# A cross network with its first layer's products split into high and low parts

## The chip, the cores and the metric

One core of a Trainium2 chip runs the whole kernel in one launch. The metric is device time in microseconds (us), the median of several runs. The engines are TensorE (PE for its matmuls, PEld for its weight loads), VectorE (DVE), ScalarE (ACT), GpSimd (POOL) and SyncE (SP, which here only issues DMAs).

## What is computed

512 rows each look up 39 table rows of 16 numbers (x0, float32). A cross network of three layers with 128 maps each follows, and a small MLP on top:

```
z   = einsum('bfd,bgd->bfgd', x0, xk).reshape(b, f * g, d)
cur = einsum('bpd,pm->bmd', z, W)
xk  = cur
...
result = sum(concatenate(outs, axis=1), axis=-1)
h = maximum(concatenate([result, dense]) @ W_top1 + b_top1, 0)
h = maximum(h @ W_top2 + b_top2, 0)
y = h @ W_top3
```

## The kernel before

**Groups and row tiles.** The 512 rows are 16 groups of 32 rows. 8 rows by 16 numbers fill 128 partitions, so there are 64 row tiles T, four to a group, and 16 to a chunk of 128 rows. The text below writes T mod 4 where the place of a row tile in its group matters.

**Layer 1** (one pass for a group, 512 columns) multiplies pairs of features. Pairs that differ by the same cyclic shift are joined, and all pairs lie in seven tiles of pairs, k = 0 to 6, of 117 partitions (the last two have 78). `spread` on SyncE (line 288) brings shifted copies of x0 into `pairs` and `factor` by DMA. VectorE multiplies tiles 0, 1 and 3 in place (line 871), GpSimd tiles 2, 4, 5 and 6 (line 366). TensorE then adds seven plain float32 matmuls into `l1bank` (line 478). `LAYER1_IN` (line 82) says in which row tile: for group g and T0 = 4(g - 1) it is tile 0 in T0 - 1, tiles 1 and 2 in T0, tiles 3 and 4 in T0 + 1, tiles 5 and 6 in T0 + 2. So T mod 4 = 3 has one matmul of layer 1, and T mod 4 = 0, 1, 2 have two. GpSimd's own products (`PPAIRS_IN`, line 84) come after its fold of the row tile before: tile 2 in T mod 4 = 3, tile 4 in 0, tiles 5 and 6 in 1.

**Layer 2** is the bulk. In each row tile TensorE goes through ten groups of features, q = 0 to 9 (four features, 512 columns; three in the last). Each is three products of high and low parts of the operands, declared float32r (lines 519 to 521), into one of five banks of PSUM in turn (`ybank`). Group q waits until the bank of group q - 5 is read (lines 508 to 511). ScalarE reads six of the groups (`ACT_Q` = 0, 2, 3, 5, 6, 8) into a ring of three `prod` buffers (line 709). VectorE reads the other four by eight steps that run in the order of `STEPS` (line 55): steps 0 and 1 read groups 1 and 4, step 2 adds the products of groups 2 and 3, step 3 adds that of 5, step 4 reads group 7, step 5 adds group 6, step 6 reads group 9, step 7 adds group 8 (lines 919 and 925). GpSimd folds the two sums of a row tile in three adds (lines 374 to 381) while the next row tile runs.

**The slot.** After group 8 and ahead of group 9 TensorE runs `slot(T)` (line 525): first layer 1 of that row tile, then parts of layer 3 and of the MLP for the chunk before, transposes, and one product for layer 3 (line 495). All engines run their queue in order, and every wait is a semaphore ahead of the instruction that needs it. In most chunks the last two row tiles and the first of the next have no work of layer 3 in their slots; they are called the turn of a chunk below.

Of the kernel before, what the change touches and what calls it, by code (L numbers as in the profile page):

```python
# [22 lines left out]
SPT = 3  # L23
# [40 lines left out]
PAIRS1_BEFORE = {(2, 4): [0, 1, 2], (2, 6): [3], (3, 3): [4, 5, 6]}  # L64


LAYER1_IN = {2: (1, [0, 1, 2]), 3: (1, [3, 4, 5, 6])}
VPAIRS_IN = {}
PPAIRS_IN = {}
for group in range(2, NGROUPS):  # L70
    T0 = GT * (group - 1)
    if group == 2:
        LAYER1_IN.update({T0 + 1: (group, [0, 1, 2]), T0 + 2: (group, [3, 4, 5, 6])})
        VPAIRS_IN.update({T0: (group, [0, 1]), T0 + 1: (group, [3])})
        PPAIRS_IN.update({T0: (group, [2]), T0 + 1: (group, [4, 5, 6])})
        continue
    if group == 3:
        LAYER1_IN.update({T0: (group, [0, 1]), T0 + 1: (group, [2, 3]), T0 + 2: (group, [4, 5, 6])})
        VPAIRS_IN.update({T0 - 1: (group, [0, 1]), T0: (group, [3])})
        PPAIRS_IN.update({T0 - 1: (group, [2]), T0: (group, [4, 5, 6])})  # L80
        continue
    LAYER1_IN.update({T0 - 1: (group, [0]), T0: (group, [1, 2]), T0 + 1: (group, [3, 4]), T0 + 2: (group, [5, 6])})
    VPAIRS_IN.update({T0 - 2: (group, [0]), T0 - 1: (group, [1]), T0: (group, [3])})
    PPAIRS_IN.update({T0 - 2: (group, [2]), T0 - 1: (group, [4]), T0: (group, [5, 6])})
LAST_L1 = {T: group for T, (group, ks) in LAYER1_IN.items() if ks[-1] == NK - 1}
X0P_IN = {2: 1}
X0P_IN.update({GT * (group - 1) + 1: group for group in range(2, NGROUPS)})
# [38 lines left out]
def build(nc, t):  # L126
# [3 lines left out]
    with ctx:  # L130
        def sb(name, shape, dt=fp32):
            return ctx.enter_context(nc.sbuf_tensor(name, shape, dt))

        def sem(name):
            return ctx.enter_context(nc.semaphore(name))
# [1 line left out]
        unit_ids = sb("unit_ids", [128, 2, UNIT_GATHERS], i32)  # L137
        unit_row_ids = sb("unit_row_ids", [128, UNIT_GATHERS], i32)
        ids = sb("ids", [128, NGROUPS, FPL], i32)
        row_ids = sb("row_ids", [128, (NGROUPS - 1) * FPL], i32)  # L140
        rows = sb("rows", [128, 2, FPL, D])
        unit_rows = sb("unit_rows", [128, UNIT_GATHERS, D])
        x0per = sb("x0per", [128, 2, GB, D])
        factor = sb("factor", [SPT * F0, 2, 512])
        pairs = sb("pairs", [SPT * F0, 2, NK, 512])
        x0pos = sb("x0pos", [128, 2, GT, FP])
# [15 lines left out]
        sum1 = sb("sum1", [M, NCH, CH])  # L162
        sum2 = sb("sum2", [M, CH])
        s3 = sb("s3", [M, CH])
        denseT = sb("denseT", [D, B])
        wt1 = sb("wt1", [128, 3, 512])
        wt1d = sb("wt1d", [D, 512])
        bt1 = sb("bt1", [128, 4])
        wt2 = sb("wt2", [128, 4, 256])
        bt2 = sb("bt2", [128, 2])  # L170
        wt3 = sb("wt3", [128, 2])
        h1 = sb("h1", [128, 4, CH])
        h2 = sb("h2", [128, 2, CH])
        y = sb("y", [1, B])
        ident = sb("ident", [128, 128])
        shift = sb("shift", [128, PER])
        shift_factor = sb("shift_factor", [128, SPT * F0])
        rowmask = sb("rowmask", [128, TB])

        ybank = [ctx.enter_context(nc.psum_tensor(f"ybank{i}", [128, 512], fp32)) for i in range(RING)]  # L180
# [22 lines left out]
        x0pos_ready = sem("x0pos_ready")  # L203
        w2h_ready, w2l_ready = sem("w2h_ready"), sem("w2l_ready")
        l1_full, l1_drained = sem("l1_full"), sem("l1_drained")
        x1h_ready, x1_ready = sem("x1h_ready"), sem("x1_ready")
        y_ready = sem("y_ready")
        prod_ready = sem("prod_ready")
# [28 lines left out]
        def multiplied(group, k):  # L237

            if group < UNIT_GROUPS:
                return vpairs_ready, (group + 1) * NK + k + 1  # L240
            if k in VPAIRS:
                return vpairs_ready, (UNIT_GROUPS + 1) * NK + (group - 2) * len(VPAIRS) + VPAIRS.index(k) + 1
            return ppairs_ready, (group - 2) * len(PPAIRS) + PPAIRS.index(k) + 1

        def gram_rows(c):

# [4 lines left out]
        def _(sp):  # L251
# [69 lines left out]
            spread(3)  # L321
            sp.dma_start(w3[:], t["f2"].rearrange("(f g) m -> g f m", g=M)).then_inc(w3_in, 16)
            sp.dma_start(wt1[:], t["wt1"][0:384, :].rearrange("(k p) n -> p k n", p=128)).then_inc(top_in, 16)
            sp.dma_start(wt1d[:], t["wt1"][384:400, :]).then_inc(top_in, 16)
            sp.dma_start(wt2[:], t["wt2"].rearrange("(k p) n -> p k n", p=128)).then_inc(top_in, 16)
            sp.dma_start(bt1[:], t["bt1"]).then_inc(top_in, 16)
            sp.dma_start(bt2[:], t["bt2"]).then_inc(top_in, 16)
            sp.dma_start(wt3[:], t["wt3"]).then_inc(top_in, 16)
            sp.dma_start(denseT[:], t["denseT"]).then_inc(top_in, 16)
            for group in range(2, NGROUPS):  # L330
                diagonal(group)
                if group + 2 < NGROUPS:
                    spread(group + 2)
            sp.wait_ge(aux_drained, mlp3_use(NCH - 1) + 1)
            sp.dma_start(t["out"].rearrange("b o -> o b"), y[:]).then_inc(out_done, 16)
            sp.wait_ge(out_done, 16)

        @block.gpsimd
        def _(pool):
# [9 lines left out]
            def gather(group, ks):  # L349
                p = group % 2  # L350
                if group >= 3 and 0 in ks:
                    pool.wait_ge(bounced[p], by_parity(group - 2, 16))
                for k in ks:
                    at = (group - 1) * FPL + k
                    nc.gpsimd.indirect_dma_start(  # L355
                        rows[:, p, k, :], None, t["table"],
                        bass.IndirectOffsetOnAxis(ap=row_ids[:, at:at + 1].bitcast(u32), axis=0)
                        ).then_inc(rows_in[p], 16)

            def multiply_pairs(group, ks):  # L360
# [54 lines left out]
        def _(pe):  # L415
# [18 lines left out]
            def unit0():  # L434


                n = UNITS[0][1] * D
                x0 = x0per[:, 0, 0:n // D, :].rearrange("p b d -> p (b d)")
                pe.wait_ge(unit_in[0], 16)
                nc.tensor.matmul(ybank[-1][0:SPT * F0, 0:n], shift_factor[:], x0, start=True, stop=True  # L440
                                 ).then_inc(shifted_full, 1)
                for k in range(NK):
                    nc.tensor.matmul(ybank[k // 2][0:SPT * F0, k % 2 * n:(k % 2 + 1) * n],
                                     shift[:, k:k + SPT * F0], x0, start=True, stop=True).then_inc(shifted_full, 1)
                x0_transposed(0, range(0, n // 128)).then_inc(x0p_full, 1)
                for k in range(NK):
                    m = PAIR_ROWS[k]
                    pe.wait_ge(vpairs_ready, k + 1)
                    last = nc.tensor.matmul(l1bank[:, 0:n], w1[0:m, k, :], pairs[0:m, 0, k, 0:n],
                                            start=(k == 0), stop=(k == NK - 1))  # L450
                last.then_inc(l1_full, 1)
# [19 lines left out]
            def layer1(group, ks):  # L471
                p = group % 2
                if ks[0] == 0:
                    pe.wait_ge(l1_drained, after_group(group - 1))
                for k in ks:
                    n = PAIR_ROWS[k]
                    pe.wait_ge(*multiplied(group, k))
                    last = nc.tensor.matmul(l1bank[:], w1[0:n, k, :], pairs[0:n, p, k, :],  # L478
                                            start=(k == 0), stop=(k == NK - 1))
                if ks[-1] == NK - 1:  # L480
                    last.then_inc(l1_full, 1)
# [156 lines left out]
        def _(act):  # L638
# [58 lines left out]
            def tile(T):  # L697
                group, i = T // GT, T % GT
                p = group % 2
                if group == 0:  # L700
                    act.wait_ge(x0pos_ready, unit_of(T) + 1)
                elif i == 0:
                    act.wait_ge(x0pos_ready, after_group(group))
                for n, q in enumerate(ACT_Q):
                    ahead = NSTEPS if n >= PRODS else 0
                    act.wait_ge(acc_step, T * NSTEPS + (ahead + step_of(ACT_Q[(n - PRODS) % NA]) + 1))
                    act.wait_ge(y_ready, T * NQ + (q + 1))
                    for j, f in enumerate(GROUPS[q]):
                        done = nc.scalar.activation(prod[:, n % PRODS, j * M:(j + 1) * M],  # L709
                                                    ybank[q % RING][:, j * M:(j + 1) * M], ACT.Copy,  # L710
                                                    scale=x0pos[:, p, i, f:f + 1])
                    done.then_inc(prod_ready, 1)
                    if q == SLOT_AFTER:
                        slot(T)

            def slot(T):
                c, tt = T // TPC, T % TPC
# [77 lines left out]
        def _(dve):  # L795
# [11 lines left out]
            for j, start in enumerate(FACTOR_START):  # L807
                nc.vector.tensor_copy(shift_factor[:, j * F0:(j + 1) * F0], shift[:, start:start + F0]
                                      ).then_inc(shift_step, 1)
            dve.wait_ge(ids_in, 16)  # L810
            nc.vector.tensor_tensor(row_ids[:].rearrange("p (g k) -> p g k", k=FPL), ids[:, 0:NGROUPS - 1, :],
                                    ids[:, NGROUPS - 1:NGROUPS, :].broadcast_to([128, NGROUPS - 1, FPL]),
                                    ALU.add).then_inc(group_ids_step, 1)
            dve.wait_ge(w1_step, 1)
# [50 lines left out]
            def multiply_pairs(group, ks):  # L865
                p = group % 2
                dve.wait_ge(factor_in[p], from_unit1(group, 16 * SPT))
                for k in ks:
# [2 lines left out]
                    nc.vector.tensor_tensor(pairs[0:n, p, k, :], pairs[0:n, p, k, :], factor[0:n, p, :],  # L871
                                            ALU.mult).then_inc(vpairs_ready, 1)

            def layer1(group):
                p = group % 2
                dve.wait_ge(x1h_ready, after_group(group))
# [7 lines left out]
            def tile(T):  # L884
# [15 lines left out]
                for n, (kind, used) in enumerate(STEPS):  # L900
                    if T == UNIT1_IN and n == UNIT1_BEFORE:
                        unit1_pairs()
                    if T == UNIT1_IN and n == SIDE_BEFORE:
                        unit_layer1(1)
                    if (T, n) in PAIRS1_BEFORE:
                        multiply_pairs(1, PAIRS1_BEFORE[T, n])
                    if n == SIDE_BEFORE and T in VPAIRS_IN:
# [116 lines left out]
```

## Time and profile before

| what | value |
|---|---|
| median of 3 runs | 665.82 us (665.31 to 668.77) |
| the profiled execution | 667.09 us |
| its span, first to last instruction | 665.4 us |
| mean granted TensorE clock | 1.000 (2.4 GHz) |
| TensorE matmuls busy | 644.2 us, 97% of the span |
| TensorE's share of the chain that ended last | 89% |
| VectorE, ScalarE, GpSimd busy | 522.2, 489.2 and 435.5 us |

The trace belongs to the profiled execution, so its instructions are measured against 667.09 us. Busy time counts an engine's instructions, not its waits; matmuls are pipelined, and a record is longer than the distance to the next one, which is what counts for a stream.

### The profile page before, as it was taken

How to read it: one execution, taken by the hardware profiler on the slowest of the kernel's cores; microseconds unless marked ns; L12 is line 12 of the kernel's file. 1: busy time of each engine (PE TensorE's matmuls, PEld its weight loads, DVE VectorE, ACT ScalarE, POOL GpSimd, SP SyncE). 2: the span in 40 equal slices, each digit the busy share in tenths (PEclk: the TensorE clock that was granted, in tenths of full speed). 3: DMA queues.
4: the chain of work that ended last, by engine and by line, in shares of the span. 5: the costliest groups of instructions: out<-in, count | busy, mean ns of one | idle time of the engine just before them, and what ended most of it. 6: DMA issues, size and time to landing. Idle time of an engine off the chain costs nothing.

```text
span 665.4 us, 10944 instructions
## 1 busy us (share of the span) xinstructions
PE 644.2 (97%) x2896; PEld 493.7 (74%) x2896; DVE 522.2 (78%) x1332; ACT 489.2 (74%) x1677; POOL 435.5 (65%) x416
## 2 busy tenths in 40 slices
PE   4989989999999999999999999999999999999997
PEld 1666757777777777777777787778777777778876
DVE  3798979797978879787886978877896887887770
ACT  1666868887878768777886867877886777788871
POOL 7785887979787667757777775866778672342210
DMA  4544367322314040321405032140412314000000
GB/s 116 146 124 127 73 169 208 87 60 46 101 30 117 13 135 1 87 60 28 120 6 140 2 90 58 27 120 4 123 23 52 95 26 118 1 6 1 2 0 1
DMA packets 64909, 45.64 MB, mean 69 GB/s; under 512 B 36438, under 2 KB 47648, under 8 KB 64847
## 3 DMA queue, kind: packets, MB, share of 16 engines
q1 hardware_dynamic: 54335, 40.25, 22.4%
q0 software_dynamic: 5120, 1.32, 2.2%
q10 hardware_dynamic: 5391, 3.37, 1.8%
q8 instruction: 23, 0.38, 0.2%
q14 instruction: 40, 0.32, 0.2%
HBM read 38.47 MB, written 5.22 MB: 66 GB/s over the span
## 4 chain that ended last, share of the span: by engine, by line
PE 89%; DVE 3%; POOL 3%; ACT 2%; issue 1%; DMA 1%; ACTq 0%; DVEq 0%; POOLq 0%
PE ybank L519 20%; PE ybank L521 20%; PE ybank L520 19%; PE l1bank L478 13%; PE gbank L495 5%; PE aux L567 5%; DVE scaled L919 1%; ACT prod L709 1%; PE aux L594 1%; POOL rows L355 1%; PE gbank L607 1%; PE gbank L424 1%; POOL pairs L366 1%; DMA prod<-in_w1b 1%; DVE added L925 1%
## 5 line engine op out<-in xcount | busy, mean ns | idle before, releaser
L709 ACT ACTIVATE prod<-ybank,x0pos 128x128 f32<-128x128 f32 x1536 | 415.7, 381 | 69.2 <-PE ybank L521 40.0
L519 PE MATMUL ybank<-w2h,x1h 128*128 128x512 f32 (+1 forms) x640 | 262.7, 411 | 2.0 <-DVE x1l L850 1.2
L919 DVE SCALAR_TENSOR_TENSOR scaled<-ybank,x0pos,scaled 128x128 f32<-128x128 f32 x704 | 199.2, 344 | 80.4 <-PE ybank L521 79.8
L521 PE MATMUL ybank<-w2h,x1l 128*128 128x512 f32 (+1 forms) x640 | 247.1, 386 | 0.0
L520 PE MATMUL ybank<-w2l,x1h 128*128 128x512 f32 (+1 forms) x640 | 246.6, 385 | 0.0
L355 POOL DMA_INDIRECT rows<-in_table,row_ids x150 | 177.6, 1184 | 38.8 <-issue 34.1
L374 POOL TENSOR_TENSOR both<-scaled,added 128x512 f32<-128x512 f32 x63 | 82.2, 1305 | 151.2 <-DVE added L925 150.9
L925 DVE TENSOR_TENSOR added<-prod,added 128x512 f32<-128x512 f32 x192 | 141.7, 738 | 7.0 <-ACT prod L709 5.8
L519 PEld LDWEIGHTS ybank<-w2h,x1h 128*128 128x128 f32 x640 | 120.4, 188 | 33.1 <-DVE scaled L919 5.0
L520 PEld LDWEIGHTS ybank<-w2l,x1h 128*128 128x128 f32 x640 | 120.3, 188 | 25.3
L521 PEld LDWEIGHTS ybank<-w2h,x1l 128*128 128x128 f32 x640 | 120.1, 188 | 23.2
L478 PE MATMUL l1bank<-pairs,w 117*128 117x512 f32 (+1 forms) x210 | 99.8, 593 | 2.5 <-POOL pairs L366 1.7
L919 DVE SCALAR_TENSOR_TENSOR scaled<-ybank,x0pos,prod 128x128 f32<-128x128 f32 x256 | 72.0, 345 | 19.5 <-ACT prod L709 13.1
L366 POOL TENSOR_TENSOR pairs<-pairs,factor 117x512 f32<-117x512 f32 (+1 forms) x56 | 82.6, 1486 | 0.0
L925 DVE TENSOR_TENSOR added<-prod 128x512 f32<-128x512 f32 x64 | 67.0, 1046 | 0.0
L694 ACT COPY gram<-gbank 128x320 f32<-128x320 f32 x64 | 47.4, 741 | 25.8 <-PE gbank L495 25.8
L478 PEld LDWEIGHTS l1bank<-pairs,w 117*128 117x128 f32 (+1 forms) x210 | 39.4, 189 | 31.9 <-issue 23.3
L376 POOL TENSOR_TENSOR both<-both 128x256 f32<-128x256 f32 x63 | 47.0, 746 | 4.9
L567 PEld LDWEIGHTS aux<-gram,w 128*128 128x128 f32 x312 | 38.7, 192 | 12.8 <-issue 11.5
L495 PE MATMUL gbank<-x0diag,x 128*128 128x320 f32 x128 | 47.1, 449 | 0.5 <-DVE x L941 0.5
L567 PE MATMUL aux<-gram,w 128*128 128x128 f32 x312 | 39.0, 275 | 0.8 <-ACT gram L694 0.8
L381 POOL TENSOR_TENSOR x<-both 128x128 f32<-128x128 f32 x63 | 35.4, 561 | 4.9
(77 smaller groups left out, 237.9 us busy)
## 6 DMA issues: line engine op xcount, KB each, us to landing
pairs<-x0t SPq DMA_DIRECT2D x90, 234.0 KB
x0t<-x0per SPq DMA_DIRECT2D x45, 78.0 KB
factor<-x0t SPq DMA_DIRECT2D x45, 78.0 KB
gram<-in_f ACTq DMA_DIRECT2D x3, 832.0 KB, 7.3
rows<-in_table,row_ids POOLq DMA_INDIRECT x150
pairs<-x0t SPq DMA_DIRECT2D x15, 156.0 KB
x0diag<-x0pos SPq DMA_DIRECT2D x120, 10.0 KB
bounce<-rows SPq DMA_DIRECT2D x15, 80.0 KB, 1.6
```

The source lines that it names most:

```text
L355: nc.gpsimd.indirect_dma_start(rows[:, p, k, :], None, t["table"], bass.IndirectOffsetOnAxis(ap=row_ids[:, at:at + 1].bitcast(u32), axis=0 ...
L366: nc.gpsimd.tensor_tensor(pairs[0:n, p, k, :], pairs[0:n, p, k, :], factor[0:n, p, :], ALU.mult).then_inc(ppairs_ready, 1)
L374: nc.gpsimd.tensor_tensor(both[:], scaled[:, slot, :], added[:, slot, :], ALU.add).then_inc(joined, 1)
L478: last = nc.tensor.matmul(l1bank[:], w1[0:n, k, :], pairs[0:n, p, k, :], start=(k == 0), stop=(k == NK - 1))
L495: nc.tensor.matmul(gbank[:, 0:TB * FP], x2[:, i, :], x0diag[:, group % 2, i, :, :].rearrange("p r f -> p (r f)"), start=True, stop=True).t ...
L519: nc.tensor.matmul(out, x1h[:, p, pos], high, start=True, stop=False)
L520: nc.tensor.matmul(out, x1h[:, p, pos], low, start=False, stop=False)
L521: nc.tensor.matmul(out, x1l[:, p, pos], high, start=False, stop=True).then_inc(y_ready, 1)
L567: last = nc.tensor.matmul(out, w3[:, f, :], right, start=(f == 0), stop=(f == F0 - 1))
L709: done = nc.scalar.activation(prod[:, n % PRODS, j * M:(j + 1) * M], ybank[q % RING][:, j * M:(j + 1) * M], ACT.Copy, scale=x0pos[:, p, i, ...
L919: last = nc.vector.scalar_tensor_tensor(out=scaled[:, slot, cols], in0=ybank[q % RING][:, cols], scalar=x0pos[:, p, i, f:f + 1], in1=start ...
L925: last = nc.vector.tensor_tensor(added[:, slot, :], terms[0], terms[1] if len(terms) > 1 else added[:, slot, :], ALU.add)
```

## The change

Layer 1's tiles of pairs 0, 2, 4 and 6 of groups 4 to 15 (48 matmuls) are no longer multiplied in plain float32. ScalarE copies the tile into `split_h` as float32r (`high`), VectorE subtracts that from the tile into `split_l` (`low`), and TensorE adds three float32r products (high weights by high part, low weights by high part, high weights by low part). Both copies have one buffer each. The weights `w1` are split once, in row tile 6. `high` stands ahead of ScalarE's third group (q = 3) and `low` ahead of VectorE's step 3, in the same row tile in whose slot the products run.

To make room, small tiles share memory: the row ids overwrite `ids`, `wt1d`, `denseT` and `y` lie in unused partitions of `x0per` (their loads wait for unit 0's shifts), and what only the start uses lies in `h1` and `h2`.

```diff
+SPLIT_FROM, SPLIT = 4, [0, 2, 4, 6]
+HIGH_BEFORE, LOW_BEFORE = 2, 3
+W1_SPLIT_IN = 6
...
+SPLIT_IN = {T: (group, k) for T, (group, ks) in LAYER1_IN.items() for k in ks if group >= SPLIT_FROM and k in SPLIT}
...
-        row_ids = sb("row_ids", [128, (NGROUPS - 1) * FPL], i32)
...
+        beside = x0per[:].rearrange("p a b d -> p (a b d)")
+        wt1d, denseT, y = beside[64:64 + D, 0:512], beside[64:64 + D, 512:512 + B], beside[96:97, 0:B]
...
+        split_h = sb("split_h", [SPT * F0, 512], fp32r)
+        split_l = sb("split_l", [SPT * F0, 512], fp32r)
+        w1h = sb("w1h", [SPT * F0, len(SPLIT), M], fp32r)
+        w1l = sb("w1l", [SPT * F0, len(SPLIT), M], fp32r)
...
+            sp.wait_ge(shifted_full, NK + 1)
+            sp.dma_start(wt1d, t["wt1"][384:400, :]).then_inc(top_in, 16)
...
                 for k in ks:
                     n = PAIR_ROWS[k]
+                    if group >= SPLIT_FROM and k in SPLIT:
+                        i = SPLIT.index(k)
+                        pe.wait_ge(w1l_ready, 1)
+                        pe.wait_ge(split_low, split_index(group, k) + 1)
+                        nc.tensor.matmul(l1bank[:], w1h[0:n, i, :], split_h[0:n, :], start=(k == 0), stop=False)
+                        nc.tensor.matmul(l1bank[:], w1l[0:n, i, :], split_h[0:n, :], start=False, stop=False)
+                        last = nc.tensor.matmul(l1bank[:], w1h[0:n, i, :], split_l[0:n, :],
+                                                start=False, stop=(k == NK - 1))
+
+                        if k < NK - 1:
+                            last.then_inc(split_used, 1)
+                        continue
...
                 for n, q in enumerate(ACT_Q):
+                    if n == HIGH_BEFORE and T == W1_SPLIT_IN:
+                        nc.scalar.copy(w1h[:], w1[:, ::2, :]).then_inc(w1h_ready, 1)
+                    if n == HIGH_BEFORE and T in SPLIT_IN:
+                        high(*SPLIT_IN[T])
...
+            def high(group, k):
+                n = PAIR_ROWS[k]
+                before_split(act, group, k)
+                act.wait_ge(*multiplied(group, k))
+                nc.scalar.copy(split_h[0:n, :], pairs[0:n, group % 2, k, :]).then_inc(split_high, 1)
...
+            def low(group, k):
+
+                n = PAIR_ROWS[k]
+                dve.wait_ge(split_high, split_index(group, k) + 1)
+                nc.vector.tensor_tensor(split_l[0:n, :], pairs[0:n, group % 2, k, :], split_h[0:n, :].bitcast(fp32),
+                                        ALU.subtract).then_inc(split_low, 1)
+
...
+                    if n == LOW_BEFORE and T == W1_SPLIT_IN:
+                        dve.wait_ge(w1h_ready, 1)
+                        nc.vector.tensor_tensor(w1l[:], w1[:, ::2, :], w1h[:].bitcast(fp32), ALU.subtract
+                                                ).then_inc(w1l_ready, 1)
+                    if n == LOW_BEFORE and T in SPLIT_IN:
+                        low(*SPLIT_IN[T])
```

`before_split` makes `high` wait until the products of the split before it have been run.

## Rows read from the trace of the kernel before

**Rows 1.** The page's first part: busy time, share of the span, instructions
```profile
span 665.4 us, 10944 instructions
...
PE 644.2 (97%) x2896; PEld 493.7 (74%) x2896; DVE 522.2 (78%) x1332; ACT 489.2 (74%) x1677; POOL 435.5 (65%) x416
```
**Rows 2.** Windows, row tile T = 39: length; busy PE, PEld, DVE, ACT, POOL; clock; DMA
```profile
405.00:414.23 9.23, 9.23 (x46) 7.39 (x45) 8.89 (x22) 7.25 (x26) 5.94 (x6) 1.00 0.04 5
```
**Rows 3.** Timeline of TensorE in T = 39 (start us, length us, instruction)
```profile
410.51 0.39 PE L519 MATMUL ybank<-w2h,x1h 128*128 128x512 f32 x1
...
411.19 1.02 PE L478 MATMUL l1bank<-pairs,w 117*128 117x512 f32 x2
412.05 1.28 PE L567 MATMUL aux<-gram,w 128*128 128x128 f32 x10
```
**Rows 4.** Groups by line, shapes apart: weight loads, ScalarE's and VectorE's nearest operations
```profile
L520 PEld LDWEIGHTS ybank<-w2l,x1h 128*128 128x128 f32 x640 | 120.3, 188 | 25.3
...
L690 ACT CAST x1h<-l1bank 128x512 fp32r<-128x512 f32 x15 | 8.8, 585 | 10.0 <-PE l1bank L478 10.0
...
L871 DVE TENSOR_TENSOR pairs<-pairs,factor 117x512 f32<-117x512 f32 x48 | 32.4, 685 | 0.0
```
**Rows 5.** Timeline of T = 39: ScalarE, GpSimd and VectorE ahead of the slot
```profile
407.34 3.20 ACT L709 ACTIVATE prod<-ybank,x0pos 128x128 f32<-128x128 f32 x12 [0.24 <-PE ybank L521]
...
409.42 1.29 POOL L366 TENSOR_TENSOR pairs<-pairs,factor 117x512 f32<-117x512 f32 x1
...
410.04 1.22 DVE L925 TENSOR_TENSOR added<-prod 128x512 f32<-128x512 f32 x1
411.29 0.69 DVE L925 TENSOR_TENSOR added<-prod,added 128x512 f32<-128x512 f32 x1
```
**Rows 6.** Timeline about 84 us: TensorE waits for GpSimd ahead of layer 1
```profile
83.69 1.26 POOL L366 TENSOR_TENSOR pairs<-pairs,factor 117x512 f32<-117x512 f32 x1
...
85.01 1.12 PE L478 MATMUL l1bank<-pairs,w 117*128 117x512 f32 x2 [1.52 <-POOL pairs L366]
```
**Rows 7.** Timeline of T = 37: GpSimd, VectorE and TensorE
```profile
388.74 2.96 POOL L366 TENSOR_TENSOR pairs<-pairs,factor 117x512 f32<-117x512 f32 x2
...
389.06 1.51 DVE L925 TENSOR_TENSOR added<-prod 128x512 f32<-128x512 f32 x1
390.61 1.64 DVE L925 TENSOR_TENSOR added<-prod,added 128x512 f32<-128x512 f32 x1
...
390.47 1.88 PE L478 MATMUL l1bank<-pairs,w 117*128 117x512 f32 x4
```
**Rows 8.** Timeline of T = 1: VectorE and GpSimd in turn
```profile
37.47 1.83 DVE L925 TENSOR_TENSOR added<-prod 128x512 f32<-128x512 f32 x1
39.23 0.94 DVE L843 TENSOR_TENSOR pairs<-pairs,factor 117x256 f32<-117x256 f32 x1
...
38.82 1.06 POOL L376 TENSOR_TENSOR both<-both 128x256 f32<-128x256 f32 x1
```
**Rows 9.** Timeline of T = 36: VectorE and TensorE
```profile
379.01 1.51 DVE L925 TENSOR_TENSOR added<-prod 128x512 f32<-128x512 f32 x1
...
380.42 1.88 PE L478 MATMUL l1bank<-pairs,w 117*128 117x512 f32 x4
```
**Rows 10.** Timeline of T = 30: VectorE and TensorE
```profile
323.06 0.68 DVE L925 TENSOR_TENSOR added<-prod 128x512 f32<-128x512 f32 x1
...
324.47 1.88 PE L478 MATMUL l1bank<-pairs,w 117*128 117x512 f32 x4
```
**Rows 11.** Timeline of T = 32, the turn of a chunk: VectorE and GpSimd
```profile
340.14 0.68 DVE L925 TENSOR_TENSOR added<-prod 128x512 f32<-128x512 f32 x1
341.03 0.69 DVE L925 TENSOR_TENSOR added<-prod,added 128x512 f32<-128x512 f32 x1 [0.21 <-ACT prod L709]
...
340.14 1.00 POOL L381 TENSOR_TENSOR x<-both 128x128 f32<-128x128 f32 x1
341.10 1.75 POOL L366 TENSOR_TENSOR pairs<-pairs,factor 117x512 f32<-117x512 f32 x1
```

More of the change, by code:

```diff
@@ L139, in build @@
         ids = sb("ids", [128, NGROUPS, FPL], i32)
-        row_ids = sb("row_ids", [128, (NGROUPS - 1) * FPL], i32)
         rows = sb("rows", [128, 2, FPL, D])
-        unit_rows = sb("unit_rows", [128, UNIT_GATHERS, D])
         x0per = sb("x0per", [128, 2, GB, D])
+        beside = x0per[:].rearrange("p a b d -> p (a b d)")
+        wt1d, denseT, y = beside[64:64 + D, 0:512], beside[64:64 + D, 512:512 + B], beside[96:97, 0:B]
         factor = sb("factor", [SPT * F0, 2, 512])
@@ L164, in build @@
         s3 = sb("s3", [M, CH])
-        denseT = sb("denseT", [D, B])
         wt1 = sb("wt1", [128, 3, 512])
-        wt1d = sb("wt1d", [D, 512])
         bt1 = sb("bt1", [128, 4])
@@ L173, in build @@
         h2 = sb("h2", [128, 2, CH])
-        y = sb("y", [1, B])
+        at_start = h1[:].rearrange("p k b -> p (k b)")
+        shift, shift_factor = at_start[:, 0:PER], at_start[:, PER:PER + SPT * F0]
+        unit_rows = h2[:].rearrange("p k b -> p (k b)")[:, 0:UNIT_GATHERS * D].rearrange("p (k d) -> p k d", d=D)
+        split_h = sb("split_h", [SPT * F0, 512], fp32r)
+        split_l = sb("split_l", [SPT * F0, 512], fp32r)
+        w1h = sb("w1h", [SPT * F0, len(SPLIT), M], fp32r)
+        w1l = sb("w1l", [SPT * F0, len(SPLIT), M], fp32r)
         ident = sb("ident", [128, 128])
-        shift = sb("shift", [128, PER])
-        shift_factor = sb("shift_factor", [128, SPT * F0])
         rowmask = sb("rowmask", [128, TB])
@@ L205, in build @@
         l1_full, l1_drained = sem("l1_full"), sem("l1_drained")
+        split_high, split_low, split_used = sem("split_high"), sem("split_low"), sem("split_used")
+        w1h_ready, w1l_ready = sem("w1h_ready"), sem("w1l_ready")
         x1h_ready, x1_ready = sem("x1h_ready"), sem("x1_ready")
@@ L243, in multiplied, with split_index @@
             return ppairs_ready, (group - 2) * len(PPAIRS) + PPAIRS.index(k) + 1
+        def split_index(group, k):
+            return (group - SPLIT_FROM) * len(SPLIT) + SPLIT.index(k)
         def gram_rows(c):
@@ L323, in _ @@
             sp.dma_start(wt1[:], t["wt1"][0:384, :].rearrange("(k p) n -> p k n", p=128)).then_inc(top_in, 16)
-            sp.dma_start(wt1d[:], t["wt1"][384:400, :]).then_inc(top_in, 16)
+            sp.wait_ge(shifted_full, NK + 1)
+            sp.dma_start(wt1d, t["wt1"][384:400, :]).then_inc(top_in, 16)
             sp.dma_start(wt2[:], t["wt2"].rearrange("(k p) n -> p k n", p=128)).then_inc(top_in, 16)
@@ L328, in _ @@
             sp.dma_start(wt3[:], t["wt3"]).then_inc(top_in, 16)
-            sp.dma_start(denseT[:], t["denseT"]).then_inc(top_in, 16)
+            sp.dma_start(denseT, t["denseT"]).then_inc(top_in, 16)
             for group in range(2, NGROUPS):
@@ L334, in _ @@
             sp.wait_ge(aux_drained, mlp3_use(NCH - 1) + 1)
-            sp.dma_start(t["out"].rearrange("b o -> o b"), y[:]).then_inc(out_done, 16)
+            sp.dma_start(t["out"].rearrange("b o -> o b"), y).then_inc(out_done, 16)
             sp.wait_ge(out_done, 16)
@@ L353, in gather @@
                 for k in ks:
-                    at = (group - 1) * FPL + k
                     nc.gpsimd.indirect_dma_start(
                         rows[:, p, k, :], None, t["table"],
-                        bass.IndirectOffsetOnAxis(ap=row_ids[:, at:at + 1].bitcast(u32), axis=0)
+                        bass.IndirectOffsetOnAxis(ap=ids[:, group - 1, k:k + 1].bitcast(u32), axis=0)
                         ).then_inc(rows_in[p], 16)
@@ L439, in unit0 @@
                 pe.wait_ge(unit_in[0], 16)
-                nc.tensor.matmul(ybank[-1][0:SPT * F0, 0:n], shift_factor[:], x0, start=True, stop=True
+                nc.tensor.matmul(ybank[-1][0:SPT * F0, 0:n], shift_factor, x0, start=True, stop=True
                                  ).then_inc(shifted_full, 1)
@@ L714, in tile, with before_split @@
                         slot(T)
+            def before_split(engine, group, k):
+                n = split_index(group, k)
+                if n % len(SPLIT):
+                    engine.wait_ge(split_used, n - n // len(SPLIT))
+                elif n:
+                    engine.wait_ge(l1_full, after_group(group - 1))
+            def high(group, k):
[3 more added lines that the diff above has]
+                nc.scalar.copy(split_h[0:n, :], pairs[0:n, group % 2, k, :]).then_inc(split_high, 1)
             def slot(T):
@@ L810, in _ @@
             dve.wait_ge(ids_in, 16)
-            nc.vector.tensor_tensor(row_ids[:].rearrange("p (g k) -> p g k", k=FPL), ids[:, 0:NGROUPS - 1, :],
+            nc.vector.tensor_tensor(ids[:, 0:NGROUPS - 1, :], ids[:, 0:NGROUPS - 1, :],
                                     ids[:, NGROUPS - 1:NGROUPS, :].broadcast_to([128, NGROUPS - 1, FPL]),
```

## The prediction

> **What bounds the kernel now.** I read the page's busy times first, then windows as long as one row tile, then the timeline of one tile, engine by engine. TensorE is busy for 644.2 of 665.4 us, and in row tile T = 39 for all of its 9.23 us, at the full clock (1.00); VectorE works 8.89 us of that tile, ScalarE 7.25 [rows 1, 2]. So TensorE's stream is the time: what shortens the stream is won, and what makes it wait is lost, both in full. The other engines matter where TensorE waits for them.
>
> **What the split saves.** In the stream the distance to the next matmul counts, not the length of a record. Three float32r products of group 8 run from 410.51 to 411.19, which is 0.68 us or 0.227 each. One plain float32 matmul of layer 1 makes two records and runs from 411.19 to 412.05, which is 0.86 us [rows 3]. Three split products have the shape of the former (117 rows in place of 128), so each split saves 0.18 us, and 48 of them (4 in each of groups 4 to 15) save **8.6 us**. The third weight load of a split is taken at nothing: float32r products 0.227 us apart already carry a load of 0.188 us each [rows 3, 4].
>
> A rule of the Trainium skill speaks against that. Its page "TensorE: Matmul & The Clock Gate", in the section on packing small matmuls, states that a weight load overlaps a running matmul only when the two use different row groups. By the rule one load more in each of 48 splits would cost 9.0 us, the whole saving; the trace disagrees, since two loads and products that follow each other on all 128 rows take 0.227 us each.
>
> **What ScalarE adds.** 48 copies of 117x512. The nearest row is its copy of the same width from PSUM, 0.585 us [rows 4]; twelve products in 3.20 us show 0.255 us from one to the next, so 0.12 us of a record lie beside the next one and the product of group 3 moves back by about 0.47 us. It ends today at 409.52 (eighth of those twelve), and VectorE's step 2 begins at 410.04 [rows 5], 0.5 us later: the copy just fits. The bank that ScalarE then frees is wanted for group 8 at 410.51 [rows 3], 1.0 us after 409.52, so the ring doesn't stop TensorE either. Bounds: nothing, or 0.1 us a tile; I take nothing. The pairs that the copy waits for were multiplied a row tile earlier.
>
> **What VectorE adds, and who waits for it.** 48 subtractions of 117x512, two inputs in SBUF like the pair product of 0.685 us [rows 4]. VectorE has room for them in long tiles, and behind them stand its steps 3 to 7, whose banks TensorE wants only after the slot. What is new is a wait at the head of TensorE's slot: the split products stand in order behind `split_low`, ahead of all of layer 3, the product for the gram and group 9. So the question is when `low` ends against when TensorE gets there. `low` comes right after step 2, which is where step 3 stands today; its end can be read from today's rows. When TensorE does wait, it restarts late: GpSimd's product ended at 84.95, the matmul's record began at 85.01, and two records took 1.12 us where two took 1.02 without a wait [rows 3, 6]. That is 0.06 + 0.10 = 0.16 us.
>
> By the tile of pairs:
>
> - **Tile 0** (T mod 4 = 3; T = 39 stands for all twelve). It is the only matmul of layer 1 in its slot, so TensorE is there at 411.19 [rows 3]. Step 2 is issued at 410.04 and ends only at 411.26: it takes 1.22 us, because GpSimd's product of 409.42 to 410.71 holds it up; step 3, free of that, takes 0.69 [rows 5]. `low` can start about 0.08 us ahead of the end of step 2 and ends at 411.87. TensorE restarts as if at 412.03, which is **0.84 us** late, twelve times: **10.1 us**. Without the hold-up step 2 would end at 410.77, `low` at 411.38, and the wait would be 0.35 us: 4.2 us.
> - **Tile 4** (T mod 4 = 1). Tile 3 runs ahead of it in the slot, so TensorE gets there at 390.47 + 0.86 = 391.33. Here GpSimd has two products in a row, and they hold up step 2 (1.51 us, to 390.57) and again step 3 (1.64 us, to 392.25) [rows 7]. `low` takes step 3's place and ends at 392.25; TensorE is 392.25 + 0.16 - 391.33 = **1.08 us** late. The trace has this pattern in eight of the twelve tiles: **8.6 us**. Can `low` slip in ahead of GpSimd's second product, since it follows step 2 without a gap? Row tile 1 shows that case: a sum of VectorE held up until 39.30, the next VectorE product issued at 39.23 without waiting for it, and GpSimd's operation, issued at 38.82, went in between; the VectorE product took 0.94 us [rows 8]. The one that has waited goes next.
> - **Tile 2** (T mod 4 = 0). TensorE gets there at 380.42 + 0.86 = 381.28; step 2 ends at 380.52 [rows 9], `low` 0.60 later at 381.12. Nothing, at most 0.1 us.
> - **Tile 6** (T mod 4 = 2). GpSimd only gathers then. Step 2 starts at 323.06 plus 0.33 (the copy on ScalarE now ends after it), `low` ends at 324.67, and TensorE gets there at 324.47 + 0.86 = 325.33 [rows 10]. Nothing.
> - **Tiles 2 and 4 at the turn of a chunk**, four each, are not held up today: GpSimd's fold comes later there, and its product of 341.10 itself waits for step 3 (1.75 us in place of 1.29) [rows 5, 11]. With step 2 later by 0.33 us, `low` is issued 0.60 after it at 341.07, and the product of 341.10 is due at the same time. If that goes first, it ends at 342.39 and `low` some 0.55 us later, as step 2 does behind a product in T = 39 (410.71 to 411.26); TensorE gets there 2.27 us after step 2's present start, as in T = 36, at 342.41. It is then 342.94 + 0.16 - 342.41 = 0.7 us late; in tile 4, where two products can come ahead, about 1 us more; if `low` is first, nothing. I take 0.7 for all eight: **5.6 us**, with 0 and 9.6 as bounds.
>
> Nothing is late next: where TensorE waits 0.8 us, VectorE and ScalarE gain more room than `low` (0.69) and the copy (0.47) take. Without these waits VectorE would have 0.34 us left in T = 39 [rows 2] and `low` would make it late for the next row tile.
>
> **At no cost:** the weights' split in row tile 6 (one copy and one subtraction of the size above, 1.3 us if nothing covered them); the ids added in place; the shared memory, whose one new wait on SyncE stands for shifts done before SyncE gets that far, ahead of loads that are needed at row tile 16.
>
> **Sum.** -8.6 + 10.1 + 8.6 + 5.6 = +15.7 us. Against the profiled execution of 667.09 us that is 682.8; that one is 1.27 us above the median of 665.82, so I put **681.5 us**. With the bounds of the turns: 675.9 to 685.5.
>
> **The rivals.**
> 1. *`low` gets in ahead of GpSimd* in tile 4. It then ends at 391.18 and costs nothing there, as in tile 2: -8.6 + 10.1 = +1.5, 667.3 us, up to 672 with the turns. Against it: rows 8. For it: `low` waits for no result of step 2, and that one case is early in the run.
> 2. *The other side: GpSimd moves out of the way.* If its products no longer coincide with step 2 or `low`, tile 0 waits 0.35 us and the rest nothing: -8.6 + 4.2, **661.4 us**; with no wait at all 657.2. The place is GpSimd's product of 409.42: it would have to end ahead of 410.04 or start after 411.3. The point from which it decides is a mean wait of 0.18 us per split. Against it: GpSimd's fold starts from the end of the row tile before, which moves along with the stream.
> 3. *The weight loads show*: 48 x 0.188 = 9.0 us more, 690.5 us. Against it: 0.227 us per product with its load [rows 3, 4].
>
> That the change doesn't run as float32r can be left out: its tiles are declared as those of line 519.
>
> **How the numbers follow.** The forecast has 0.58: its largest terms stand on records that repeat from group to group. Rival 1 has 0.20, rival 2 has 0.17, rival 3 has 0.05. About 0.5% (3.3 us) is what a measurement of this kernel can tell from no change. Faster: 0.14 from rival 2. Same: 0.09 of rival 1 (up to 669.1) and 0.03 of rival 2, 0.12. Slower: 0.74. The range leaves out rival 3 and nearly all of rival 2 and reaches past the bounds by about 1 us: 664 to 686.
>
> **What would show it.** In the new trace: three records 0.227 us apart in place of two 0.43 apart (saving right); TensorE idle ahead of the first split product, released by VectorE's subtraction, 0.7 to 0.9 us in T mod 4 = 3 and about 1 us in T mod 4 = 1, nothing in the other two; subtractions of 0.69 us but of 1.6 to 1.8 in T mod 4 = 1. Wrong would be: subtractions that all take 0.69 us (rival 1 or 2), step 2 at 0.68 us in T mod 4 = 3 (rival 2), products of a split 0.4 us apart (rival 3), or waits on `ybank` in place of `split_low`.

## The result and the profile after

The change is slower: 687.91 us (median of 4 runs, 687.22 to 689.35) against 666.89 us (four runs of the kernel before; the 665.82 above was of three), a ratio of 1.0327 with the interval 1.0298 to 1.0356, or 21.0 us more. The forecast was 681.5 us, with a range to 686; the time lies above it.

The page of the kernel after (busy time, and the chain that ended last):

```profile
span 686.8 us, 11221 instructions
...
PE 642.7 (94%) x2944; PEld 499.2 (73%) x2944; DVE 556.2 (81%) x1381; ACT 514.7 (75%) x1726; POOL 440.8 (64%) x416
...
PE 64%; DVE 17%; ACT 9%; issue 4%; POOL 4%; DMA 1%; DVEq 0%; ACTq 0%; POOLq 0%
```

TensorE's busy time has hardly moved, but the span has grown by 21.4 us: its share fell from 97% [rows 1] to 94%, and in the chain from 89% to 64%. Part of the new waiting counts as busy, since the last record ahead of a gap reaches into it (0.39 us long where the next product would follow after 0.23). The chain now runs through VectorE and ScalarE.

Who waited for whom (engine and line, who let it go: us in total, times, the longest):

```profile
PEld l1bank L498 <- issue: 47.8, 48, 2.2
...
PE l1bank L498 <- DVE split_l L925: 22.2, 28, 1.4
```

L498 is the first product of a split, L925 the subtraction `low`. 28 of 48 splits wait for it, 22.2 us in all; the 47.8 us ahead of the weight loads are called issue, as nothing that the profile shows released them.

Groups by line, shapes apart (xcount | busy us, mean ns of one | idle before):

```profile
L925 DVE TENSOR_TENSOR split_l<-pairs,split_h 117x512 fp32r<-117x512 f32 x36 | 37.3, 1035 | 0.0
L761 ACT CAST split_h<-pairs 117x512 fp32r<-117x512 f32 x36 | 22.9, 635 | 0.0
...
L498 PE MATMUL l1bank<-split_h,w1h 117*128 117x512 f32 x36 | 16.9, 469 | 22.2 <-DVE split_l L925 22.2
...
L925 DVE TENSOR_TENSOR split_l<-pairs,split_h 78x512 fp32r<-78x512 f32 x12 | 8.2, 682 | 0.0
```

The twelve subtractions of tile 6 take 0.68 us, like the pair product of that width [rows 4]; those of tiles 0, 2 and 4 take 1.04 on average. Fewer partitions are not the reason, as single records show. Row tile T = 51 (T mod 4 = 3, tile 0), timeline:

```profile
545.76 1.14 DVE L985 TENSOR_TENSOR added<-prod 128x512 f32<-128x512 f32 x1
546.82 0.68 DVE L925 TENSOR_TENSOR split_l<-pairs,split_h 117x512 fp32r<-117x512 f32 x1
...
545.05 1.30 POOL L383 TENSOR_TENSOR pairs<-pairs,factor 117x512 f32<-117x512 f32 x1
...
546.58 0.39 PE L550 MATMUL ybank<-w2h,x1l 128*128 128x512 f32 x1
547.65 0.47 PE L498 MATMUL l1bank<-split_h,w1h 117*128 117x512 f32 x1 [0.67 <-DVE split_l L925]
547.95 0.39 PE L499 MATMUL l1bank<-split_h,w1l 117*128 117x512 f32 x1
548.18 0.40 PE L500 MATMUL l1bank<-split_l,w1h 117*128 117x512 f32 x1
548.41 0.83 PE L596 MATMUL aux<-gram,w 128*128 128x128 f32 x6
```

GpSimd's product (545.05 to 546.35) holds up step 2, `low` ends at 547.50, and the first split product begins at 547.65. Without a wait it would have begun 0.23 us after 546.58, at 546.81. From the second product on they are 0.23 us apart, weight loads included. Row tile T = 37 (T mod 4 = 1, tile 4), whose records before are [rows 7]:

```profile
401.54 1.13 DVE L985 TENSOR_TENSOR added<-prod 128x512 f32<-128x512 f32 x1 [0.30 <-ACT prod L742]
402.59 1.75 DVE L925 TENSOR_TENSOR split_l<-pairs,split_h 117x512 fp32r<-117x512 f32 x1
404.26 0.68 DVE L985 TENSOR_TENSOR added<-prod,added 128x512 f32<-128x512 f32 x1
...
400.83 2.96 POOL L383 TENSOR_TENSOR pairs<-pairs,factor 117x512 f32<-117x512 f32 x2
...
402.56 1.02 PE L507 MATMUL l1bank<-pairs,w 117*128 117x512 f32 x2
404.49 0.47 PE L498 MATMUL l1bank<-split_h,w1h 117*128 117x512 f32 x1 [0.91 <-DVE split_l L925]
```

`low` has taken the long place of step 3 between GpSimd's two products: 1.75 us, and step 3 behind it is short. TensorE stands 404.49 - 403.42 = 1.07 us. And the same tile of pairs at the turn of a chunk, T = 33:

```profile
359.61 1.65 DVE L985 TENSOR_TENSOR added<-prod 128x512 f32<-128x512 f32 x1 [0.30 <-ACT prod L742]
361.18 1.75 DVE L925 TENSOR_TENSOR split_l<-pairs,split_h 117x512 fp32r<-117x512 f32 x1
...
359.41 2.97 POOL L383 TENSOR_TENSOR pairs<-pairs,factor 117x512 f32<-117x512 f32 x2
...
360.63 1.02 PE L507 MATMUL l1bank<-pairs,w 117*128 117x512 f32 x2
363.07 0.47 PE L498 MATMUL l1bank<-split_h,w1h 117*128 117x512 f32 x1 [1.42 <-DVE split_l L925]
```

GpSimd's first product was issued 0.20 us ahead of step 2, so both VectorE operations are held up, and TensorE stands 363.07 - 361.49 = 1.58 us.

Row tiles compared between the two traces, by the start of their first layer 2 product (us per row tile; forecast is the wait of the prediction less 0.18):

| row tiles T = 11 to 58 | number | forecast | measured | sum measured |
|---|---|---|---|---|
| tile 0 (T mod 4 = 3) | 12 | +0.66 | +0.76 | +9.1 |
| tile 4 (1), not at a turn | 8 | +0.90 | +0.98 | +7.9 |
| tile 4 at a turn | 4 | +0.52 | +1.50 | +6.0 |
| tile 2 (0), not at a turn | 8 | -0.18 | -0.10 | -0.8 |
| tile 2 at a turn | 4 | +0.52 | +0.41 | +1.7 |
| tile 6 (2) | 12 | -0.18 | -0.16 | -1.9 |

At a turn means T = 12, 16, 32, 48 for tile 2 and T = 13, 17, 33, 49 for tile 4; T = 12 and 13 lie in the first chunk, in which no slot has work of layer 3, and behave like the others. The sum is +21.9 us. The other row tiles don't change, except that row tile 1 took 12.81 us in the profiled execution before and 11.67 in the one after. The first eleven row tiles together took 110.6 and 109.5 us there, and 109.1 to 111.8 in the kernels below that differ only later, so that is not the change.

### The profile page after: what moved, and what is told of

It reads as the page before. It is cut to its first block, busy times and chain, and to the rows that moved or that the text cites. A ratio compares the mean times of both kernels' runs of the same rounds, so it can differ in the third digit from the quotient of the medians.

```text
span 686.8 us, 11221 instructions
## 1 busy us (share of the span) xinstructions
PE 642.7 (94%) x2944; PEld 499.2 (73%) x2944; DVE 556.2 (81%) x1381; ACT 514.7 (75%) x1726; POOL 440.8 (64%) x416
## 4 chain that ended last, share of the span: by engine, by line
PE 64%; DVE 17%; ACT 9%; issue 4%; POOL 4%; DMA 1%; DVEq 0%; ACTq 0%; POOLq 0%
PE ybank L548 13%; PE ybank L550 13%; PE ybank L549 12%; ACT prod L742 8%; PE gbank L524 5%; PE aux L596 5%; DVE scaled L979 5%; DVE added L985 5%; DVE split_l L925 5%; PE l1bank L507 5%; PE l1bank L498 3%; PE l1bank L500 2%; PE l1bank L499 2%; ACT split_h L761 1%; PE aux L623 1%
## 5 line engine op out<-in xcount | busy, mean ns | idle before, releaser
L742 ACT ACTIVATE prod<-ybank,x0pos 128x128 f32<-128x128 f32 x1536 | 422.9, 388 | 60.0 <-PE ybank L550 40.8
L372 POOL DMA_INDIRECT rows<-in_table,ids x150 | 191.1, 1274 | 38.7 <-issue 33.5
L985 DVE TENSOR_TENSOR added<-prod,added 128x512 f32<-128x512 f32 x192 | 133.0, 693 | 1.8 <-ACT prod L742 1.6
L383 POOL TENSOR_TENSOR pairs<-pairs,factor 117x512 f32<-117x512 f32 (+1 forms) x56 | 79.0, 1423 | 0.0
L507 PE MATMUL l1bank<-pairs,w 117*128 117x512 f32 (+1 forms) x114 | 56.6, 594 | 2.5 <-POOL pairs L383 1.7
L498 PE MATMUL l1bank<-split_h,w1h 117*128 117x512 f32 (+1 forms) x48 | 26.4, 550 | 22.2 <-DVE split_l L925 22.2
L925 DVE TENSOR_TENSOR split_l<-pairs,split_h 117x512 fp32r<-117x512 f32 (+1 forms) x48 | 45.4, 947 | 0.0
L498 PEld LDWEIGHTS l1bank<-split_h,w1h 117*128 117x128 f32 (+1 forms) x48 | 9.0, 186 | 47.8 <-issue 47.8
```

The costliest lines, as they stand in the source:

```text
L372: nc.gpsimd.indirect_dma_start(rows[:, p, k, :], None, t["table"], bass.IndirectOffsetOnAxis(ap=ids[:, group - 1, k:k + 1].bitcast(u32), a ...
L383: nc.gpsimd.tensor_tensor(pairs[0:n, p, k, :], pairs[0:n, p, k, :], factor[0:n, p, :], ALU.mult).then_inc(ppairs_ready, 1)
L925: nc.vector.tensor_tensor(split_l[0:n, :], pairs[0:n, group % 2, k, :], split_h[0:n, :].bitcast(fp32), ALU.subtract).then_inc(split_low, 1)
L985: last = nc.vector.tensor_tensor(added[:, slot, :], terms[0], terms[1] if len(terms) > 1 else added[:, slot, :], ALU.add)
```

## The experiments

Theory W is the prediction's: the loss is TensorE standing in its slot for `low`, and how late that is follows from its place on VectorE and from GpSimd's products. The rivals are named in each expectation. The second time of each pair is that of the kernel before, run together with the experiment.

**The rest of the change alone**

```diff
-SPLIT_FROM, SPLIT = 4, [0, 2, 4, 6]
+SPLIT_FROM, SPLIT = 16, [0, 2, 4, 6]
```

> Only the rest of the change: no group is split, the weights are still split in row tile 6, the small tiles share memory. Theory W (the loss is TensorE waiting in its slot for VectorE's low part): as the kernel before, 666.9 us within 1.5. Rival M (the shared memory or the moved loads cost): a good part of the 21 us, 672 or more.

665.65 us against 665.53, ratio 1.000 (0.9991 to 1.0010). The shared memory, the moved loads and the weights' split cost nothing that shows.

**The products alone**

```diff
-for k in ks if group >= SPLIT_FROM and k in SPLIT}
+for k in ks if group == SPLIT_FROM and k == 0}
...
-                        pe.wait_ge(split_low, split_index(group, k) + 1)
+                        pe.wait_ge(split_low, 1)
+                        pe.wait_ge(*multiplied(group, k))
```

> All 48 splits run as three float32r products, but on the parts of one tile that is split once, so that nothing is copied or subtracted in the other 47; the output is that of other data. Theory W: TensorE's stream alone gets shorter by 48 x 0.16 to 0.18 us, so 658.3 to 659.5 us. Rival P (the three products or their weight loads are themselves slower than one plain product): 675 us or more.

659.22 us against 665.53, ratio 0.9904 (0.9887 to 0.9920): 6.3 us faster. Rival P falls. A row tile gets 0.16 us shorter on average (0.13 to 0.17 by tile of pairs); the row tile of the one split that is made, T = 11, still waits and gets 0.84 longer.

**The copies and subtractions alone**

```diff
-                        pe.wait_ge(w1l_ready, 1)
-                        pe.wait_ge(split_low, split_index(group, k) + 1)
-                        nc.tensor.matmul(l1bank[:], w1h[0:n, i, :], split_h[0:n, :], start=(k == 0), stop=False)
-                        nc.tensor.matmul(l1bank[:], w1l[0:n, i, :], split_h[0:n, :], start=False, stop=False)
-                        last = nc.tensor.matmul(l1bank[:], w1h[0:n, i, :], split_l[0:n, :],
+                        pe.wait_ge(*multiplied(group, k))
+                        last = nc.tensor.matmul(l1bank[:], w1[0:n, k, :], pairs[0:n, p, k, :],
```

So that nothing is overwritten too early, each copy waits for the subtraction before it, and SyncE for a group's last subtraction ahead of the load that reuses its tiles.

> ScalarE copies and VectorE subtracts all 48 tiles where the change does, but TensorE runs the plain products and waits for neither part; the parts are thrown away. Theory W: the two engines' work lies beside the stream, 666 to 669 us, the upper end if VectorE gets late at the turns of the chunks. Rival E (the added work of ScalarE and VectorE slows the ring of banks): 675 us or more, with TensorE waiting ahead of the layer 2 products.

666.31 us against 665.53, ratio 1.0013 (1.0003 to 1.0022). The same work on ScalarE and VectorE costs 0.8 us when TensorE doesn't wait for it. With the run before, the two halves of the change add up to about -5.5 us; the 21 us come from tying them together.

**Both parts earlier**

```diff
-HIGH_BEFORE, LOW_BEFORE = 2, 3
+HIGH_BEFORE, LOW_BEFORE = 1, 1
```

> The change with the copy ahead of ScalarE's second group and the subtraction ahead of VectorE's second step, so that the low part ends at 4.5 to 5 us of a row tile, before TensorE reaches its slot at 6.2. Theory W: the waits are gone and the saving is left, 659 to 662 us. Rival E: the same work on both engines, so still 680 us or more, the wait now ahead of layer 2.

660.83 us against 665.53, ratio 0.9928 (0.9911 to 0.9944). This is the whole change with the two pieces elsewhere in their queues, and it beats both kernels. Row tile T = 51 of it:

```profile
520.62 0.68 DVE L925 TENSOR_TENSOR split_l<-pairs,split_h 117x512 fp32r<-117x512 f32 x1
...
521.58 1.29 POOL L383 TENSOR_TENSOR pairs<-pairs,factor 117x512 f32<-117x512 f32 x1
...
522.70 0.39 PE L550 MATMUL ybank<-w2h,x1l 128*128 128x512 f32 x1
522.93 0.40 PE L498 MATMUL l1bank<-split_h,w1h 117*128 117x512 f32 x1
```

`low` ends at 521.30, 1.6 us ahead of the product that needs it and ahead of GpSimd's product; the stream has no gap (522.70 to 522.93).

**Only the copy earlier**

```diff
-HIGH_BEFORE, LOW_BEFORE = 2, 3
+HIGH_BEFORE, LOW_BEFORE = 1, 3
```

> The change with only ScalarE's copy moved, ahead of its second group; the subtraction stays behind VectorE's step 2. Theory W: step 2 is no longer late, so at the turns of the chunks it is issued ahead of GpSimd's first product again, and TensorE waits for tile 4 there 0.5 to 0.7 us in place of 1.7 (four times); the other waits stay (0.9 us for tile 0, 1.1 us for tile 4 elsewhere). That is 4 to 5 us less than the change and still 16 to 18 us above the kernel before. Rival L (the copy's place on ScalarE is what matters): most of the 21 us gone.

682.56 us against 666.19, ratio 1.0234 (1.0197 to 1.0271), or +16.4 us as theory W has it. Row tile T = 33, to be laid beside that of the change:

```profile
355.55 0.73 DVE L985 TENSOR_TENSOR added<-prod 128x512 f32<-128x512 f32 x1
356.20 1.77 DVE L925 TENSOR_TENSOR split_l<-pairs,split_h 117x512 fp32r<-117x512 f32 x1
...
355.69 3.42 POOL L383 TENSOR_TENSOR pairs<-pairs,factor 117x512 f32<-117x512 f32 x2
...
356.92 1.02 PE L507 MATMUL l1bank<-pairs,w 117*128 117x512 f32 x2
358.12 0.47 PE L498 MATMUL l1bank<-split_h,w1h 117*128 117x512 f32 x1 [0.19 <-DVE split_l L925]
```

Step 2 is issued 0.14 us ahead of GpSimd's product and takes 0.73 us instead of 1.65; `low` waits for one product only, and TensorE for 358.12 - 357.78 = 0.34 us instead of 1.58. The row tiles of tile 4 at a turn get 0.28 us longer in place of 1.50; those of tile 0 (+0.73) and of tile 4 elsewhere (+0.98) stay as they were.

**Only the subtraction earlier, by one step**

```diff
-HIGH_BEFORE, LOW_BEFORE = 2, 3
+HIGH_BEFORE, LOW_BEFORE = 2, 2
```

> The change with only VectorE's subtraction moved, one step up, ahead of step 2; the copy stays where the change has it. Theory W: the subtraction takes the place of step 2, which ends at 6.26 us of a row tile where GpSimd holds it up: TensorE waits about 0.25 us for tile 0 and not at all for the others, so 4 to 6 us below the kernel before. Rival L: little change against the change, 15 us or more above the kernel before.

663.59 us against 666.19, ratio 0.9948 (0.9928 to 0.9967): one VectorE instruction exchanged with its neighbour turns 21 us lost into 2.6 won. The gain is less than the 4 to 6 expected: row tiles of tile 0 get 0.14 us longer, a wait of 0.30 where 0.25 was put down, and at the turns VectorE is late, so the row tiles of tiles 2 and 4 win 0.08 and lose 0.04 where 0.16 was to be won.

**Layer 1 last in the slot**

```diff
-                if T in LAYER1_IN:
-                    layer1(*LAYER1_IN[T])
...
                 if T > 0:
                     gram_product(T - 1)
+                if T in LAYER1_IN:
+                    layer1(*LAYER1_IN[T])
```

> The change as it is on ScalarE, VectorE and GpSimd, but TensorE runs layer 1 last in its slot, behind layer 3, the MLP and the gram's product. Theory W: the subtraction ends as late as in the change, but TensorE has other work until then; only tile 0 at the turns (0.4 us) and tile 4 in the first chunk (0.9 us) still wait: 3 to 6 us below the kernel before. If the added work itself costs, the 21 us stay.

662.60 us against 666.19, ratio 0.9926 (0.9898 to 0.9955). Row tile T = 37 again:

```profile
389.18 1.75 DVE L925 TENSOR_TENSOR split_l<-pairs,split_h 117x512 fp32r<-117x512 f32 x1
...
389.16 1.27 PE L596 MATMUL aux<-gram,w 128*128 128x128 f32 x10
...
391.37 1.02 PE L507 MATMUL l1bank<-pairs,w 117*128 117x512 f32 x2
391.83 0.80 PE L498 MATMUL l1bank<-split_h,w1h 117*128 117x512 f32 x1
```

`low` takes its 1.75 us as in the change and ends at 390.93, but TensorE is busy until then and asks for it later. So the length of `low` costs nothing by itself; the moment at which TensorE asks decides. The waits that are left lie in part elsewhere than expected: tile 2 at the turns gets 0.23 us longer, where none was expected, as `low` takes 1.76 us there; so does tile 0 in T = 15, by 1.03; tile 4 in the first chunk (T = 13) doesn't wait.

**GpSimd's gathers ahead of its products**

```diff
-                if T in PPAIRS_IN:
-                    multiply_pairs(*PPAIRS_IN[T])
-                if T in GATHERS_IN:
+                if T >= 10 and T in GATHERS_IN:
                     gather(*GATHERS_IN[T])
+                if T in PPAIRS_IN:
+                    multiply_pairs(*PPAIRS_IN[T])
+                if T < 10 and T in GATHERS_IN:
+                    gather(*GATHERS_IN[T])
```

> The change as it is, but from row tile 10 on GpSimd issues its gathers ahead of its pair products, so that these come some 2.5 us later and no longer hold up step 2 and the subtraction. Theory W with the hold-up as its cause in tile 4: TensorE waits 0.35 to 0.4 us for tile 0, nothing for tiles 2 and 4: 2 to 4 us below the kernel before. If VectorE's operations are long for another reason than GpSimd's products, the waits stay and so do the 21 us.

671.55 us against 666.19, ratio 1.0071 (1.0049 to 1.0093): 5.4 us slower, not 2 to 4 faster. The cause it was to test is nevertheless seen, as both cases stand in one trace: T = 45, with gathers ahead of the products, and T = 57, when no gathers are left:

```profile
473.57 0.69 DVE L927 TENSOR_TENSOR split_l<-pairs,split_h 117x512 fp32r<-117x512 f32 x1
...
473.75 1.32 POOL L372 DMA_INDIRECT rows<-in_table,ids  x1 [0.30 <-issue]
...
591.98 1.75 DVE L927 TENSOR_TENSOR split_l<-pairs,split_h 117x512 fp32r<-117x512 f32 x1
...
590.22 2.96 POOL L383 TENSOR_TENSOR pairs<-pairs,factor 117x512 f32<-117x512 f32 x2
```

The same operation on the same tile of pairs takes 0.69 us beside a gather and 1.75 beside products. Tile 4 costs nothing in T = 45 (the row tile is 0.16 us shorter than before) and tile 0 about 0.45 us. I had overlooked two things. The gathers end with the last group, so from T = 53 on TensorE waits for tiles 0 and 4 again, in T = 53 for longer than in the change (+1.65 us, not +0.95): +2.9 us by T = 58. And at the turns the late products push into the next row tile and make VectorE late for the banks (+2.8 us); how much of that each collision has was not told apart.

## Why the prediction was wrong

- **What bounds, and what the split saves.** Right; 0.16 us per split (the row tiles of tile 6, and the products alone) in place of 0.18, or about 1 us in all. The Trainium skill's rule of the page "TensorE: Matmul & The Clock Gate" (packing small matmuls), that a weight load overlaps only across row groups, would have left nothing to save. The products of a split lie 0.23 us apart with their loads, and the trace disagrees.
- **What ScalarE adds.** The copy takes 0.64 us, not 0.59, and makes step 2 late by about 0.4, not 0.33 (in the row tiles of tile 0 by 0.1). With the subtractions it costs 0.8 us where TensorE waits for neither; but in the change this lateness decides at the turns who goes first (below).
- **Who waits for VectorE.** The mechanism was right, and so was its place: `low` at the end of today's step 3, TensorE ahead of it. Tile 0 waits 0.84 us with its start alone; that start is late by 547.65 - 547.50 = 0.15 us behind `low`, and its record takes 0.47 us in place of 0.39. I had 0.16 for the whole restart; it is about 0.22. With the 0.02 us less that a split saves, this is most of the 0.10 us by which tile 0, and the 0.08 by which tile 4, came out longer than forecast, 1.8 us together. In tile 2 the semaphore comes too late for the weight load to go ahead: in T = 36 `low` ends at 393.33 and the load begins at 393.44, while in tile 6 (T = 38) it begins with the record before. That is 0.08 us where I took nothing and allowed 0.1.
- **The turn of a chunk: the step that failed.** For tile 4 there I took 0.7 us and kept 1.7 as a bound; it was 1.66 (1.50 longer plus 0.16 saved), or 3.9 us more over four row tiles, the largest part of the 6.2 us that the sum was short. I read off [rows 11] that GpSimd's product starts at 341.10, which is 5.71 us after the start of T = 32, and set `low` against that. But a start isn't the time at which the product is due. The row above it has GpSimd's last add of the fold, which took 1.00 us beside step 2 where elsewhere it takes 0.46; and the fold begins when VectorE has ended the sums of the row tile before. In the change TensorE stands for tile 0 in T = 31, a wait that I had forecast myself, so VectorE has ended those sums earlier against the stream. I had left GpSimd where it was. T = 32 in four traces, in us after its start; the first column is the length of the row tile ahead of it:

| kernel | T = 31 took | fold begins | last add | GpSimd's product | step 2 |
|---|---|---|---|---|---|
| before | 8.13 | 2.56 | 4.75, takes 1.00 | 5.71 | 4.75 |
| the change | 8.94 | 2.32 | 4.51, takes 0.46 | 4.93 | 5.14 |
| only the copy earlier | 8.85 | 2.32 | 4.51, takes 0.47 | 4.93 | 4.81 |
| copies and subtractions alone | 8.13 | 3.04 | 5.24, takes 0.91 | 6.12 | 5.14 |

The lines behind it, first the start of the fold before (T = 32 starts at 335.39):

```profile
337.95 1.30 POOL L374 TENSOR_TENSOR both<-scaled,added 128x512 f32<-128x512 f32 x1 [2.32 <-DVE added L925]
```

Then fold, last add and product in the change (start 345.13):

```profile
347.45 1.28 POOL L391 TENSOR_TENSOR both<-scaled,added 128x512 f32<-128x512 f32 x1 [2.79 <-DVE added L985]
...
349.64 0.46 POOL L398 TENSOR_TENSOR x<-both 128x128 f32<-128x128 f32 x1
350.06 1.29 POOL L383 TENSOR_TENSOR pairs<-pairs,factor 117x512 f32<-117x512 f32 x1
```

And step 2, last add and product with the copies and subtractions alone (start 335.14):

```profile
340.28 0.69 DVE L982 TENSOR_TENSOR added<-prod 128x512 f32<-128x512 f32 x1
...
340.38 0.91 POOL L400 TENSOR_TENSOR x<-both 128x128 f32<-128x128 f32 x1
341.26 1.71 POOL L385 TENSOR_TENSOR pairs<-pairs,factor 117x512 f32<-117x512 f32 x1
```

So two things come together. The wait in the row tile ahead makes GpSimd's product due 0.8 us earlier. The copy doesn't, as the last two rows show: the product is as early where step 2 is hardly late, and later than before where step 2 is late but nothing waits. The run with the products alone bears it out: T = 12, behind the one row tile that waits, has the product at 4.82, and T = 16, behind one that doesn't, at 5.73 (5.71 and 5.72 before). The copy then makes step 2 late, so that it comes behind this product, and in tile 4 `low` behind the second one; T = 33, with tile 4, has the first product at 5.69 before and at 4.94 in the change and with only the copy earlier. The run with only the copy earlier takes this second part away: step 2 is back in front, and in T = 33 the wait falls from 1.58 to 0.34 us. Tile 2 at the turns was 0.57, near the 0.7 taken, but that is luck: I had `low` held up and step 2 free, and it was step 2 that was held up (1.63 us), with `low` free (0.68).

- **The rivals.** `low` did not get in ahead of GpSimd's second product in any row tile of tile 4 of the change; GpSimd did not move out of the way, and at the turns it moved into it; the weight loads don't show. VectorE and ScalarE had room for the work: even without the waits, where I expected VectorE to be late for the next row tile, it costs 0.8 us in all.
- **The range** held the upper bound of the turns, 685.5, but hardly anything for the restart and the saving, which both went the same way.

## What to carry to other kernels

Work that an engine does "beside" a full stream is free only if its result is there when the stream asks for it: for each new semaphore write down when the consumer gets to it and when the producer ends, before counting busy time. Here the same instructions cost 21 us in one place of the queue and win 5 in another. A start time in a trace is not a due time: when a change moves an instruction, look at what held up the one it is to be compared with, and at what the waits that you forecast yourself do to the work that starts behind them.

## What the runs showed of the hardware that I had not expected

- Which of VectorE and GpSimd is issued first by 0.14 or 0.20 us settles the next 3 us of both: at T = 33 step 2 takes 0.73 or 1.65 us, and TensorE waits 0.34 or 1.58.
- A float32r product that had to wait for its semaphore begins 0.15 us after the producer's end, and its record takes 0.47 in place of 0.39 us.
